# Attention regions taken in pairs: one exponential and one addition over 2048 columns in place of two over 1024, and the row of sums moved to partition 0 before its logarithm

## The chip, the cores and the metric

The kernel runs on the 8 cores of one Trainium2 chip. Every core runs the same program on its own part of the input: core c takes batch c // 2 and one half of that batch's 4096 positions as its 2048 queries. Nothing is exchanged between cores. The time is that of the slowest core, in microseconds (us) on the device; the median of three runs of the kernel before is 5321.38 us (5311.07 to 5322.7).

## The reference

Two steps, each with a residual. The attention weights are not a softmax but an inverse squared distance, normalised by its sum:

```
x: [4, 4096, 1024] fp32, 16 heads of 64
Xn = layernorm(x);  P = Xn @ W_in + b_in -> Q, K, V, G per head
dist = sqrt(max(|Q|^2 + |K|^2 - 2 Q.K, 0))
W = (1e-4 + dist) ** -2;  W = W / (1e-4 + sum(W))
H = G * (W @ V);  x = x + H @ W_out + b_out
x = x + layernorm(x) @ sign(weight).T
```

## The kernel before

Each core goes through four stages: layer norm of all 4096 rows with a transpose into `XnT` (bf16); attention over 16 heads, which takes most of the time; the output projection; a second layer norm and the product with the signs.

**A head of attention.** The 2048 queries are 4 chunks of 512, the 4096 keys 32 tiles of 128. Two key tiles by one query chunk are a *region*: 16 regions make a chunk, 64 a head, 1024 the stage. I number the regions of a head 0 to 63 and call the loop's step for region r *slot r*. Keys lie on the partitions. For a region:

- S: two matmuls give the squared distances `pS` [128, 1024] (`Kaug` and `Qaug` carry two extra rows for the norms), L488, two buffers.
- c1: ScalarE, `Lb = Ln(pS)`, L500. c2: ScalarE, `Eb = Exp(-0.5*Lb + ln(2e-4))`, L505.
- c3: VectorE, `Eb = Lb + Eb`, L510. c4: ScalarE, `wb = Exp(-Eb)` in bf16, L518. This is the weight, up to second order in the small constant.
- A: two matmuls add into `pA` [65, 512], L530; row 64 of it is the sum of weights, since `Vs` has a column of ones.

**The order within a slot.** The program is emitted by a Python loop, and every engine goes through its own list in that order. Slot r emits c1(r), c2(r), c3(r), then S(r+1), then c4(r-1) and A(r-1), at the end of a chunk an *epilogue*, and last a piece of the next head's projection.

**The projection.** `stage_proj` lays out head h+1's projection while head h is attended, and `splice` hands out its 37 groups over the 64 slots, at fixed slots. One group is empty; 24 are *projection groups* of 8 matmuls (L321, or L355 for V) into `pp`, which a VectorE operation then empties; the 8 for V have four transposes and a second VectorE copy behind them. The last 12 are *small groups*: a square on VectorE (L398), one matmul (L406), a copy (L410), and a DMA from POOL's queue. By the rule of `splice` the 24 stand at slots 3, 5, 6, 8, 10, 12, 13, 15, 17, 19, 20, 22, 24, 25, 27, 29, 31, 32, 34, 36, 38, 39, 41 and 43 (V: 24 to 36), the 12 small ones at 44, 46, 48, 50, 51, 53, 55, 57, 58, 60, 62 and 63. In slot 0 `flush_w` puts 8 casts of the next head's weights (L306) into VectorE's list.

**The epilogue** comes after a chunk's last A. Before: copy row 64 of `pA` to SBUF (L543), Ln and Exp of it on ScalarE (L545, L549), copy `pA` (L553), split the reciprocal into two bf16 halves (L556, L558), a DMA that moves them from partition 64 to partition 0 (L563), two matmuls that spread them over 64 partitions (L569, L572), the product with the copy of `pA` (L576), and the product with the gate (L582 or L587).

`Lb`, `Eb` and `pS` have two buffers, `wb` four, `pA` one.

Of the kernel before, what the change touches and what calls it, by code (L numbers as in the profile page):

```python
# [34 lines left out]
def build_nc():  # L35
# [54 lines left out]
    sqscr = salloc("sqscr", [128, D], F32)  # L90
    xst = [salloc(f"xst{i}", [128, D], F32) for i in range(2)]
# [403 lines left out]
    def emit_c12(r):  # L495
# [2 lines left out]
        if r >= 2:
            w.append((s_c3, r - 1))
        st("scalar", lambda e, ps=ps, r=r: e.activation(  # L500
            out=Lb[r % 2][:], in_=pS[ps][:], func=AF.Ln), waits=w, inc=s_c1)
        w = [(s_c1, r + 1)]
        if r >= 2:
            w.append((s_c4, r - 1))
        st("scalar", lambda e, r=r: e.activation(  # L505
            out=Eb[r % 2][:], in_=Lb[r % 2][:], func=AF.Exp, scale=-0.5, bias=LN2EPS),
           waits=w, inc=s_c2)

    def emit_c3(r):
        st("vector", lambda e, r=r: e.tensor_tensor(  # L510
            out=Eb[r % 2][:], in0=Lb[r % 2][:], in1=Eb[r % 2][:], op=ALU.add),
           waits=[(s_c2, r + 1)], inc=s_c3)

    def emit_c4(r):
        w = [(s_c3, r + 1)]
        if r >= 4:
            w.append((s_wcons, 2 * r - 6))
        st("scalar", lambda e, r=r, ws=r % 4: e.activation(  # L518
            out=wb[ws][:], in_=Eb[r % 2][:], func=AF.Exp, scale=-1.0),
           waits=w, inc=s_c4)  # L520
# [15 lines left out]

    def emit_epilogue(r_end):
        nonlocal prev_e4
        h, qc, g = rinfo(r_end)
# [5 lines left out]
        st("scalar", lambda e: e.activation(out=rn64[64:65, 512:1024],  # L545
                                            in_=rn64[64:65, 0:512],
                                            func=AF.Ln, bias=EPS),
           waits=[(s_e0, s_e0.n)], inc=s_rn)
        st("scalar", lambda e: e.activation(out=rn64[64:65, 0:512], in_=rn64[64:65, 512:1024],  # L549
                                            func=AF.Exp, scale=-1.0),  # L550
           waits=[(s_rn, s_rn.n)], inc=s_rn)
# [27 lines left out]
        prev_e4 = s_epi.n
        ec = h // 2  # L580
        if h % 2 == 0:
            st("vector", lambda e, hb=hb, qc=qc, ec=ec: e.tensor_tensor(  # L582
                out=H_ec[ec][0:64, qc * 512:(qc + 1) * 512],
                in0=T1b[:], in1=Gt[hb][:, qc * 512:(qc + 1) * 512], op=ALU.mult),
               waits=[(s_epi, s_epi.n)], inc=s_epi)
        else:
            st("vector", lambda e, hb=hb, qc=qc: e.tensor_tensor(  # L587
                out=Htmp[:], in0=T1b[:], in1=Gt[hb][:, qc * 512:(qc + 1) * 512], op=ALU.mult),
               waits=[(s_epi, s_epi.n), (s_hdma, s_hdma.n)], inc=s_epi)
# [8 lines left out]
    for r in range(NTOT):
# [303 lines left out]
```

How the kernel before makes its waits and increments, by code:

```python
            def run(eng):  # L841
                for waits, fn, inc, inc_n in steps[name]:
                    for (sm, val) in waits:
                        if val > 0:
                            eng.wait_ge(sm.h, val)
                    inst = fn(eng)
                    if inc is not None:
                        inst.then_inc(inc.h, inc_n)
```

## Time and profile before

| | |
|---|---|
| median of three runs | 5321.38 us |
| the profiled execution | 5322.05 us |
| its span on the slowest core (core 2) | 5320.5 us |
| spans of the eight cores | 5290.8 to 5320.5 us |
| mean granted TensorE clock, core 2 | 0.679 of 2.4 GHz |
| busy: TensorE matmuls, ScalarE, VectorE | 3034.6, 3179.4, 2316.6 us |

The span runs from the first to the last instruction of a core; the rest of the execution's time lies around it. Busy times are of one core and overlap between engines, and ScalarE's records overlap a little with each other, because an activation is counted to its end while the next has begun. The clock is granted in two levels, 1.2 and 2.4 GHz (0.50 and 1.00 in the views).

### The profile page before, as it was taken

The numbers are of one execution on the slowest core, as the hardware profiler recorded it, in microseconds if no ns is written. First come the engines' busy times: TensorE is split into PE (matmuls) and PEld (weight loads), VectorE is DVE, ScalarE is ACT, GpSimd is POOL, SyncE is SP. The second block draws the span as 40 slices with busy tenths as digits, with TensorE's granted clock in tenths as the row PEclk, the third lists the DMA queues.
The fourth block names the chain that finished last, engine by engine and source line by source line (L and its number), as shares of the span: only waits on it lengthen the run. The fifth ranks groups of instructions, "written<-read, shape, count | busy, mean of one in ns | idle before, by whom it ended". The sixth has DMA issues, their size and how long they took to land.

```text
span 5320.5 us, 44512 instructions; the slowest of 8 cores (5290.8 to 5320.5 us)
## 1 busy us (share of the span) xinstructions
PE 3034.6 (57%) x8912; PEld 996.8 (19%) x8912; DVE 2316.6 (44%) x2948; ACT 3179.4 (60%) x3345; POOL 145.8 (3%) x300
## 2 busy tenths in 40 slices
PE   1156566555656566665556565666656665655445
PEld 1112121111212121211212121212112121211112
DVE  4434434444444444444443434444444444444354
ACT  2116766666666667676666656676666666678300
POOL 0000000000000000000000000000000000000000
PEclk9976576766757575766667575767667675755567
DMA  2200000000000000000000000000000000000201
GB/s 76 62 8 1 1 9 2 9 1 9 1 9 1 9 2 1 9 1 9 2 9 1 9 2 9 1 1 9 2 9 1 8 2 15 1 1 1 96 24 64
DMA packets 41399, 64.08 MB, mean 12 GB/s; under 512 B 12992, under 2 KB 29376, under 8 KB 40128
## 3 DMA queue, kind: packets, MB, share of 16 engines
q1 hardware_dynamic: 31680, 58.79, 3.5%
q0 software_dynamic: 9472, 2.45, 0.3%
q8 instruction: 99, 1.62, 0.1%
q14 instruction: 148, 1.21, 0.1%
HBM read 50.39 MB, written 8.39 MB: 11 GB/s over the span
## 4 chain that ended last, share of the span: by engine, by line
PE 39%; ACT 23%; issue 20%; DVE 12%; DMA 5%; ACTq 1%; DVEq 1%; SPq 0%; POOLq 0%
PE pp L321 11%; ACT wb L518 9%; ACT Lb L500 9%; PE pA L530 8%; PE pp L355 8%; PE pS L488 6%; DMA Wst<-w_in 2%; DMA rnhl<-rnhl 2%; DVE VTc L362 2%; PE pp L406 1%; ACT Eb L505 1%; PE pS L816 1%; ACTq L845 1%; PE pS L667 1%; DVE k2row L410 1%
## 5 line engine op out<-in xcount | busy, mean ns | idle before, releaser
L500 ACT ACTIVATE Lb<-pS 128x1024 f32<-128x1024 f32 x1024 | 1036.3, 1012 | 1111.4 <-PE pS L488 1109.8
L510 DVE TENSOR_TENSOR Eb<-Lb,Eb 128x1024 f32<-128x1024 f32 x1024 | 1251.7, 1224 | 730.4 <-ACT Eb L505 641.1
L530 PE MATMUL pA<-wb,Vs 128*65 128x512 bf16 x2048 | 881.9, 525 | 1165.5 <-ACT wb L518 1159.4
L505 ACT ACTIVATE Eb<-Lb 128x1024 f32<-128x1024 f32 x1024 | 1081.8, 1056 | 154.9 <-ACT Lb L500 6.9
L518 ACT ACTIVATE wb<-Eb 128x1024 bf16<-128x1024 f32 x1024 | 1065.0, 1040 | 144.6 <-DVE Eb L510 143.8
L488 PE MATMUL pS<-Qaug,Kaug 66*128 66x512 bf16 x2048 | 824.4, 495 | 57.8 <-POOLq L426 56.2
L321 PE MATMUL pp<-XnT,Wbf 128*64 128x512 bf16 x2048 | 705.3, 506 | 39.1 <-DVE Wbf L306 24.4
L530 PEld LDWEIGHTS pA<-wb,Vs 128*65 128x65 bf16 x2048 | 255.0, 126 | 1752.7 <-issue 1712.5
L355 PE MATMUL pp<-XnT,Wbf 128*64 128x512 bf16 x1024 | 410.5, 573 | 1.7 <-DVE Kaug L340 1.0
L321 PEld LDWEIGHTS pp<-XnT,Wbf 128*64 128x64 bf16 x2048 | 264.1, 140 | 462.6 <-issue 388.0
L362 DVE TENSOR_SCALAR VTc<-pp,bin_sb 64x512 bf16<-64x512 f32 x128 | 95.1, 743 | 451.6 <-PE pp L355 451.6
L488 PEld LDWEIGHTS pS<-Qaug,Kaug 66*128 66x128 bf16 x2048 | 192.5, 112 | 460.7 <-issue 400.8
L569 PE MATMUL pA<-rnhl,ones_rowb 1*64 1x512 bf16 x64 | 38.5, 601 | 412.1 <-DMA rnhl<-rnhl 412.1
L340 DVE TENSOR_SCALAR Kaug<-pp,bin_sb 64x512 bf16<-64x512 f32 x128 | 95.5, 746 | 368.8 <-PE pp L321 368.8
L410 DVE CAST k2row<-pp 1x512 bf16<-1x512 f32 x192 | 130.3, 679 | 207.4 <-PE pp L406 207.4
L355 PEld LDWEIGHTS pp<-XnT,Wbf 128*64 128x64 bf16 x1024 | 146.9, 155 | 250.6 <-issue 235.2
L545 ACT ACTIVATE rn<-rn 1x512 f32<-1x512 f32 x64 | 40.0, 625 | 223.5 <-DVE rn L543 223.5
L225 PE MATMUL pT<-c_identb,xnf 128*128 128x128 bf16 x256 | 32.4, 307 | 198.2 <-DVE xnf L213 198.2
L576 DVE TENSOR_TENSOR T1b<-A_sb,pA 64x512 f32<-64x512 f32 x64 | 43.5, 679 | 224.2 <-PE pA L572 224.2
L331 DVE TENSOR_SCALAR Qaug<-pp,bin_sb 64x512 bf16<-64x512 f32 x64 | 47.6, 743 | 214.7 <-PE pp L321 214.7
L384 DVE TENSOR_SCALAR Gt<-pp,bin_sb 64x512 bf16<-64x512 f32 x64 | 47.7, 746 | 182.8 <-PE pp L321 182.8
L371 PE MATMUL pT<-c_identb,VTc 64*128 64x64 bf16 x512 | 35.2, 188 | 150.9 <-DVE VTc L362 150.9
(87 smaller groups left out, 1350.6 us busy)
## 6 DMA issues: line engine op xcount, KB each, us to landing
xst<-x SPq DMA_DIRECT2D x32, 512.0 KB, 3.7
Wst<-w_in SPq DMA_DIRECT2D x128, 128.0 KB, 2.2
XT<-xT SPq DMA_DIRECT2D x8, 1024.0 KB, 18.7
y<-XT SPq DMA_DIRECT2D x32, 256.0 KB, 2.1
xst<-w_out SPq DMA_DIRECT2D x8, 512.0 KB, 4.2
xst<-w_ffn SPq DMA_DIRECT2D x8, 512.0 KB, 3.6
Kaug<-k2row POOLq DMA_DIRECT2D x128, 1.0 KB, 1.5
H<-Htmp POOLq DMA_DIRECT2D x32, 64.0 KB, 1.9
```

What stands on the lines that cost most here:

```text
L321: return e.matmul(pp[0:64, :], Wbf[hb][:, c * 256 + cols0:c * 256 + cols0 + 64], XnT[:, c * SLEN + n * 512:c * SLEN + (n + 1) * 512], star ...
L340: return e.tensor_scalar(out=Kaug[hb][0:64, n * 512:(n + 1) * 512], in0=pp[0:64, :], scalar1=bin_sb[64:128, 2 * h:2 * h + 1], scalar2=None ...
L355: return e.matmul(pp[0:64, :], Wbf[hb][:, c * 256 + 128:c * 256 + 192], XnT[:, c * SLEN + n * 512:c * SLEN + (n + 1) * 512], start=(c == 0 ...
L362: return e.tensor_scalar(out=VTc[sl][:], in0=pp[0:64, :], scalar1=bin_sb[0:64, 2 * h + 1:2 * h + 2], scalar2=None, op0=ALU.add)
L406: return e.matmul(pp[0:1, :], scol[0:64, :], KQsq[sl][:], start=True, stop=True)
L410: return e.tensor_copy(out=k2row[sl][:], in_=pp[0:1, :])
L488: st("tensor", lambda e, hb=hb, qc=qc, stile=stile, ps=ps, k=k: e.matmul(pS[ps][:, k * 512:(k + 1) * 512], Kaug[hb][:, stile * 128:(stile ...
L500: st("scalar", lambda e, ps=ps, r=r: e.activation(out=Lb[r % 2][:], in_=pS[ps][:], func=AF.Ln), waits=w, inc=s_c1)
L505: st("scalar", lambda e, r=r: e.activation(out=Eb[r % 2][:], in_=Lb[r % 2][:], func=AF.Exp, scale=-0.5, bias=LN2EPS), waits=w, inc=s_c2)
L510: st("vector", lambda e, r=r: e.tensor_tensor(out=Eb[r % 2][:], in0=Lb[r % 2][:], in1=Eb[r % 2][:], op=ALU.add), waits=[(s_c2, r + 1)], in ...
L518: st("scalar", lambda e, r=r, ws=r % 4: e.activation(out=wb[ws][:], in_=Eb[r % 2][:], func=AF.Exp, scale=-1.0), waits=w, inc=s_c4)
L530: st("tensor", lambda e, hb=hb, stile=stile, ws=r % 4, k=k: e.matmul(pA[0:65, :], Vs[hb][:, stile * 65:stile * 65 + 65], wb[ws][:, k * 512 ...
```

## The change

Regions are taken in pairs; s is the number of a pair (regions 2s and 2s+1).

- c1 stays per region, into one half of an `Lb` of 2048 columns. c2, c3 and c4 are emitted once a pair, over 2048 columns. c2 writes a bf16 `Eb` that has one buffer (it was fp32 with two), and c3 writes its fp32 sum over `Lb`. `wb` has two buffers of 2048 columns in place of four of 1024.
- An odd slot r = 2s+1 emits c1(r), c2(s), c3(s), S(r+1). An even slot r = 2s emits c1(r), S(r+1), c4(s-1), and then all four matmuls of pair s-1. The pieces of the projection keep their slots.
- The epilogue copies `pA` first, then a DMA moves its row 64 to partition 0, and Ln, Exp and the split are done there.
- The staging buffers of the layer norm are freed behind it; W_out and the second weight get staging buffers of their own, whose loads wait for the last S and for the end of the output projection.

The core of the diff:

```diff
-    Lb = [salloc(f"Lb{i}", [128, 1024], F32, side="right") for i in range(2)]
-    Eb = [salloc(f"Eb{i}", [128, 1024], F32, side="right") for i in range(2)]
-    wb = [salloc(f"wb{i}", [128, 1024], BF16, side="right") for i in range(4)]
+    Lb = [salloc(f"Lb{i}", [128, 2048], F32, side="right") for i in range(2)]
+    Eb = salloc("Eb0", [128, 2048], BF16, side="right")
+    wb = [salloc(f"wb{i}", [128, 2048], BF16, side="right") for i in range(2)]
...
+    def emit_c2(s):
+        w = [(s_c1, 2 * s + 2)]
+        if s >= 1:
+            w.append((s_c3, s))
+        st("scalar", lambda e, s=s: e.activation(
+            out=Eb[:], in_=Lb[s % 2][:], func=AF.Exp, scale=-0.5, bias=LN2EPS),
            waits=w, inc=s_c2)
...
+    def emit_c3(s):
+        st("vector", lambda e, s=s: e.tensor_tensor(
+            out=Lb[s % 2][:], in0=Lb[s % 2][:], in1=Eb[:], op=ALU.add),
+           waits=[(s_c2, s + 1)], inc=s_c3)
...
-        st("vector", lambda e: e.tensor_copy(out=rn64[64:65, 0:512], in_=pA[64:65, :]),
-           waits=[(s_wcons, 2 * (r_end + 1)), (s_rn, max(0, s_rn.n - 2))], inc=s_e0)
...
+        st("gpsimd", lambda e, asl=asl: e.dma_start(out=rsrow[:], in_=A_sb[asl][64:65, :]),
+           waits=[(s_e1, e1n), (s_rn, s_rn.n)], inc=s_rsd, inc_n=16)
+        rsn = s_rsd.n
+        st("scalar", lambda e: e.activation(out=rlrow[:], in_=rsrow[:], func=AF.Ln, bias=EPS),
+           waits=[(s_rsd, rsn)], inc=s_rn)
...
-        st("gpsimd", lambda e: e.dma_start(out=rnhl[0:1, :], in_=rnhl[64:65, :]),
-           waits=[(s_epi, spl), (s_bc, s_bc.n)], inc=s_rsd, inc_n=16)
...
-        emit_c12(r)
-        emit_c3(r)
+        emit_c1(r)
+        if r % 2 == 1:
+            emit_c2(r // 2)
+            emit_c3(r // 2)
...
-        if r >= 1:
-            emit_c4(r - 1)
-            emit_A(r - 1)
+        if r % 2 == 0 and r >= 2:
+            s = r // 2
+            emit_c4(s - 1)
+            emit_A(2 * s - 2)
+            emit_A(2 * s - 1)
...
-        st("sync", lambda e, oc=oc, sl=sl: e.dma_start(out=xst[sl][:], in_=wffn_h[oc * 128:(oc + 1) * 128, :]),
-           waits=[(s_sg, max(0, s_sg.n - 1)), (s_wo, WO_DONE)], inc=s_xld[sl], inc_n=16)
+        st("sync", lambda e, oc=oc, sl=sl: e.dma_start(out=wst3[sl][:], in_=wffn_h[oc * 128:(oc + 1) * 128, :]),
+           waits=[(s_sg, max(0, s_sg.n - 1)), (s_x1, X1_DONE)], inc=s_xld[sl], inc_n=16)
```

How the lists move. ScalarE, two regions in the middle of a chunk, before (`Lb` is c1, `Eb` c2, `wb` c4):

```order
L500 ACTIVATE Lb<-pS 128x1024
L505 ACTIVATE Eb<-Lb 128x1024
L518 ACTIVATE wb<-Eb 128x1024
L500 ACTIVATE Lb<-pS 128x1024
L505 ACTIVATE Eb<-Lb 128x1024
L518 ACTIVATE wb<-Eb 128x1024
L500 ACTIVATE Lb<-pS 128x1024
```

and the same place after:

```order
L503 ACTIVATE Lb<-pS 128x1024
L511 ACTIVATE Eb<-Lb 128x2048
L503 ACTIVATE Lb<-pS 128x1024
L524 ACTIVATE wb<-Lb 128x2048
L503 ACTIVATE Lb<-pS 128x1024
L511 ACTIVATE Eb<-Lb 128x2048
```

Three instructions stood between c2 of a region and its own c4: the c4 of the region before, the next c1 and the next c2. Now one stands there, a c1.

VectorE around the projection groups of slots 8 and 10, before (L340 empties `pp`, L510 is c3):

```order
L510 TENSOR_TENSOR Eb<-Lb,Eb 128x1024 x2
L340 TENSOR_SCALAR Kaug<-pp,bin_sb 64x512
L510 TENSOR_TENSOR Eb<-Lb,Eb 128x1024 x2
L340 TENSOR_SCALAR Kaug<-pp,bin_sb 64x512
L510 TENSOR_TENSOR Eb<-Lb,Eb 128x1024
```

and after (L342 and L516):

```order
L516 TENSOR_TENSOR Lb<-Lb,Eb 128x2048
L342 TENSOR_SCALAR Kaug<-pp,bin_sb 64x512
L516 TENSOR_TENSOR Lb<-Lb,Eb 128x2048
L342 TENSOR_SCALAR Kaug<-pp,bin_sb 64x512
L516 TENSOR_TENSOR Lb<-Lb,Eb 128x2048
```

An L342 of an even slot stands ahead of the c3 of the pair that the next slot finishes, as before an L340 stood ahead of the next region's c3.

TensorE at the projection groups of slot 19 and slot 20, before (L488 S, L530 A, L321 projection):

```order
L488 MATMUL pS<-Qaug,Kaug 128x512 x2
L530 MATMUL pA<-wb,Vs 65x512 x2
L321 MATMUL pp<-XnT,Wbf 64x512 x8
L488 MATMUL pS<-Qaug,Kaug 128x512 x2
L530 MATMUL pA<-wb,Vs 65x512 x2
L321 MATMUL pp<-XnT,Wbf 64x512 x8
L488 MATMUL pS<-Qaug,Kaug 128x512 x2
```

and after (L490 S, L537 A, L323 projection):

```order
L490 MATMUL pS<-Qaug,Kaug 128x512 x2
L323 MATMUL pp<-XnT,Wbf 64x512 x8
L490 MATMUL pS<-Qaug,Kaug 128x512 x2
L537 MATMUL pA<-wb,Vs 65x512 x4
L323 MATMUL pp<-XnT,Wbf 64x512 x8
L490 MATMUL pS<-Qaug,Kaug 128x512 x4
```

A group of an odd slot now lies between two S, one of an even slot directly behind the four A.

## Rows read from the trace of the kernel before

**Rows 1.** The page: busy us of each engine (share of the span), instructions.

```profile
PE 3034.6 (57%) x8912; PEld 996.8 (19%) x8912; DVE 2316.6 (44%) x2948; ACT 3179.4 (60%) x3345; POOL 145.8 (3%) x300
```

**Rows 2.** The page: the chain that ended last, by engine.

```profile
PE 39%; ACT 23%; issue 20%; DVE 12%; DMA 5%; ACTq 1%; DVEq 1%; SPq 0%; POOLq 0%
```

**Rows 3.** Groups by form: busy and mean, then idle before it and releasers.

```profile
L510 DVE TENSOR_TENSOR Eb<-Lb,Eb 128x1024 f32<-128x1024 f32 x1024 | 1251.7, 1224 | 730.4 <-ACT Eb L505 641.1 <-DVE k2row L410 45.6 <-DVE Vs L378 33.5
```

**Rows 4.** Timeline, last head, one region: start, duration, line, operation [idle before].

```profile
4807.18 1.04 ACT L518 ACTIVATE wb<-Eb 128x1024 bf16<-128x1024 f32 x1
...
4808.13 1.00 ACT L500 ACTIVATE Lb<-pS 128x1024 f32<-128x1024 f32 x1
...
4809.28 1.06 ACT L505 ACTIVATE Eb<-Lb 128x1024 f32<-128x1024 f32 x1
...
4810.24 1.04 ACT L518 ACTIVATE wb<-Eb 128x1024 bf16<-128x1024 f32 x1
4810.44 1.23 DVE L510 TENSOR_TENSOR Eb<-Lb,Eb 128x1024 f32<-128x1024 f32 x1 [1.83 <-ACT Eb L505]
...
4811.43 1.03 PE L530 MATMUL pA<-wb,Vs 128*65 128x512 bf16 x2 [1.18 <-ACT wb L518]
```

**Rows 5.** Groups by form: operations over 512 columns.

```profile
L576 DVE TENSOR_TENSOR T1b<-A_sb,pA 64x512 f32<-64x512 f32 x64 | 43.5, 679 | 224.2 <-PE pA L572 224.2
...
L545 ACT ACTIVATE rn<-rn 1x512 f32<-1x512 f32 x64 | 40.0, 625 | 223.5 <-DVE rn L543 223.5
...
L587 DVE TENSOR_TENSOR Htmp<-T1b,Gt 64x512 bf16<-64x512 f32 x32 | 21.9, 684 | 5.5 <-DVE T1b L576 5.4
```

**Rows 6.** Timeline, middle head: projection groups, and the VectorE work behind a V group.

```profile
2739.35 1.91 PE L321 MATMUL pp<-XnT,Wbf 128*64 128x512 bf16 x8
...
2749.30 3.62 PE L321 MATMUL pp<-XnT,Wbf 128*64 128x512 bf16 x8
...
2850.44 0.74 DVE L362 TENSOR_SCALAR VTc<-pp,bin_sb 64x512 bf16<-64x512 f32 x1 [4.49 <-PE pp L355]
...
2852.39 1.23 DVE L510 TENSOR_TENSOR Eb<-Lb,Eb 128x1024 f32<-128x1024 f32 x1 [0.27 <-DVE Vs L378]
```

**Rows 7.** Busy time by stretch: with projection groups; the last head without.

```profile
2800.00:2840.00 40.00, 29.95 (x90) 10.69 (x89) 14.24 (x16) 26.41 (x27) 0.00 (x0) 0.72 0.00 1
...
4786.00:4976.00 190.00, 108.03 (x228) 30.82 (x228) 79.83 (x74) 166.31 (x173) 3.07 (x6) 0.50 0.01 1
```

**Rows 8.** Timeline: an epilogue in the last head.

```profile
4813.30 1.04 ACT L518 ACTIVATE wb<-Eb 128x1024 bf16<-128x1024 f32 x1
...
4818.51 0.68 DVE L558 TENSOR_TENSOR rnhl<-rn,rnhl 1x512 bf16<-1x512 f32 x1
...
4821.55 0.60 PE L569 MATMUL pA<-rnhl,ones_rowb 1*64 1x512 bf16 x1 [6.03 <-DMA rnhl<-rnhl]
...
4823.54 0.68 DVE L587 TENSOR_TENSOR Htmp<-T1b,Gt 64x512 bf16<-64x512 f32 x1 [0.17 <-DVE T1b L576]
...
4825.83 1.04 ACT L518 ACTIVATE wb<-Eb 128x1024 bf16<-128x1024 f32 x1
```

**Rows 9.** Timeline: end of an epilogue and of the weight casts, head start.

```profile
2714.21 0.68 DVE L587 TENSOR_TENSOR Htmp<-T1b,Gt 64x512 bf16<-64x512 f32 x1 [0.17 <-DVE T1b L576]
...
2725.25 2.36 DVE L510 TENSOR_TENSOR Eb<-Lb,Eb 128x1024 f32<-128x1024 f32 x2 [0.27 <-DVE Wbf L306]
```

**Rows 10.** Timeline: last small group of a head, next head's first S.

```profile
2697.04 0.68 DVE L410 CAST k2row<-pp 1x512 bf16<-1x512 f32 x1 [1.01 <-PE pp L406]
...
2700.40 1.86 PE L488 MATMUL pS<-Qaug,Kaug 66*128 66x512 bf16 x4 [3.53 <-POOLq L426]
```

**Rows 11.** Timeline of ScalarE: c4 of region 63, one head and the next.

```profile
2703.97 1.04 ACT L518 ACTIVATE wb<-Eb 128x1024 bf16<-128x1024 f32 x1
...
3000.29 1.04 ACT L518 ACTIVATE wb<-Eb 128x1024 bf16<-128x1024 f32 x1
```

**Rows 12.** The page: DMA issues, KB each, us to landing.

```profile
xst<-w_ffn SPq DMA_DIRECT2D x8, 512.0 KB, 3.6
```

More of the change, by code:

```diff
@@ L89, in build_nc @@
     lnrows = salloc("lnrows", [128, 8], F32)
-    sqscr = salloc("sqscr", [128, D], F32)
-    xst = [salloc(f"xst{i}", [128, D], F32) for i in range(2)]
+    sqscr = salloc("sqscr", [128, D], F32, side="right")
+    xst = [salloc(f"xst{i}", [128, D], F32, side="right") for i in range(2)]
     XnT = salloc("XnT", [128, NCH * SLEN], BF16)
@@ L493, in emit_S, with emit_c1, emit_c4 @@
                waits=w, inc=s_peS)
[L495 removed]
+    def emit_c1(r):
+        s = r // 2
         ps = r % 2
         w = [(s_peS, 2 * r + 2)]
[L498 to L506, printed above, removed]
[L507 to L519 removed]
+        if s >= 2:
+            w.append((s_c4, s - 1))
+        st("scalar", lambda e, ps=ps, s=s, r=r: e.activation(
+            out=Lb[s % 2][:, (r % 2) * 1024:(r % 2) * 1024 + 1024],
+            in_=pS[ps][:], func=AF.Ln), waits=w, inc=s_c1)
+    def emit_c2(s):
[4 more added lines that the diff above has]
+            out=Eb[:], in_=Lb[s % 2][:], func=AF.Exp, scale=-0.5, bias=LN2EPS),
+           waits=w, inc=s_c2)
+    def emit_c3(s):
+        st("vector", lambda e, s=s: e.tensor_tensor(
+            out=Lb[s % 2][:], in0=Lb[s % 2][:], in1=Eb[:], op=ALU.add),
+           waits=[(s_c2, s + 1)], inc=s_c3)
+    def emit_c4(s):
+        w = [(s_c3, s + 1)]
+        if s >= 2:
+            w.append((s_wcons, 4 * s - 4))
+        st("scalar", lambda e, s=s: e.activation(
+            out=wb[s % 2][:], in_=Lb[s % 2][:], func=AF.Exp, scale=-1.0),
            waits=w, inc=s_c4)
@@ L542, in emit_epilogue @@
         asl = n_epi % 2
-        st("vector", lambda e: e.tensor_copy(out=rn64[64:65, 0:512], in_=pA[64:65, :]),
-           waits=[(s_wcons, 2 * (r_end + 1)), (s_rn, max(0, s_rn.n - 2))], inc=s_e0)
[L545 to L550, printed above, removed]
+        st("vector", lambda e, asl=asl: e.tensor_copy(out=A_sb[asl][:], in_=pA[0:65, :]),
+           waits=[(s_wcons, 2 * (r_end + 1)), (s_epi, max(0, s_epi.n - 5)),
+                  (s_rsd, max(0, s_rsd.n - 16))], inc=s_e1)
@@ L637, in build_nc @@
     sfree("XnT")
+    wst2 = [salloc(f"wst2_{i}", [128, D], F32, side="right") for i in range(2)]
     Wout_bf = salloc("Wout_bf", [128, 8 * D], BF16, side="right")
@@ L680, in build_nc @@
     X1_DONE = s_x1.n
-    sfree("Wout_bf")
+    sfree("Wout_bf", "wst2_1", "wst2_0")
     sfree("H7", "H6", "H5", "H4", "H3", "H2", "H1", "H0")
     signWT = salloc("signWT", [128, 8 * D], BF16, side="right")
+    wst3 = [salloc(f"wst3_{i}", [128, D], F32, side="right") for i in range(2)]
+    sq2 = salloc("sq2", [128, 512], F32, side="right")
     x1n_bf = salloc("x1n_bf", [128, NCH * TOWN], BF16, side="right")
```

58 lines of the change are left out of this document (30 added, 28 removed).

## The prediction, made blind

> **What bounds the kernel now.** I read the page's busy times first, to see whether an engine is full. None is: ScalarE is busy for 60% of the span and TensorE for 57% [rows 1]. Then the chain that ended last: TensorE has 39% of it, ScalarE 23% [rows 2]. So work is handed back and forth in attention, and the price of an edit is that of the cycle it stands in. The groups by form come next: c3 on VectorE takes 1.224 us and the engine waits another 730.4 us in all for c2, so c3 has slack [rows 3].
>
> The timeline of the last head, which has no projection, shows the plain cycle. ScalarE never pauses: c4 to c1 0.95 us from start to start, c1 to c2 1.15 (it needs the result before it), c2 to c4 0.96, so 3.06 us a region and 6.12 for two [rows 4]. c3 runs from 4810.44 to 4811.67 under ScalarE's next instructions. TensorE's A starts 0.15 us after c4 ends. In the other 15 heads ScalarE also waits at c1 for S, because a projection group, 1.91 us at the high clock or 3.62 at the low one [rows 6], stands in TensorE's list between an A and the next S. The granted clock is 0.72 in a stretch with groups and 0.50 in the last head [rows 7]: by its two levels, 44% of the former's time at 2.4 GHz. One whole head, from c4 of a region 63 to the next head's, takes 3000.29 - 2703.97 = 296.3 us [rows 11].
>
> **Part 1: wider operations.** ScalarE: 512 columns take 0.625 us [rows 5] and 1024 take 1.04 [rows 4], so 0.83 for each further 1024. A c4 over 2048 holds the engine for 0.96 + 0.85 = 1.81 us, and a c2 lasts 1.06 + 0.85 = 1.91 to its end. ScalarE's own work for a pair would be 1.81 + 1.15 + 1.81 + 0.96 = 5.73, less than 6.12: that is the gain on offer, 0.4 us a pair.
>
> The Trainium skill (ScalarE: Activation LUTs, What ACT_TABLE_LOAD costs) gives about 1.99 us for 2048 columns with a pointer bias, and by it both wide activations would be 0.08 longer, 82 us over 512 pairs. Its formula gives 1.13 us at 1024 columns where c2 takes 1.06 [rows 4]; I keep the rows.
>
> VectorE: c3 over 512 columns would be 0.68 (an fp32 product, or one with a bf16 input, 0.679 and 0.684 [rows 5]), over 1024 it is 1.22 [rows 3]. So 0.54 for each 512, and c3 over 2048 takes 2.30. The bf16 `Eb` brings nothing by these rows.
>
> Now the order. Between c2(s) and c4(s) only a c1 is left to cover c3. From a start of c4: 1.81 to c1, 1.15 to c2, 1.91 to its end, 0.10 until c3, 2.30, and 0.14 until the next c4 starts, 7.4 us. A plain pair goes from 6.1 to **7.4**: the wait for c3 costs more than the width saves.
>
> **Part 2: pairs with projection groups.** I count from c4's start and say low and high for the clock. A starts at 2.05; four A hold TensorE for 1.75 or 0.95, S 0.86 or 0.45, a group 3.43 or 1.91.
>
> - *Group only in the odd slot* (9 pairs outside the special places below, 3 of them V). TensorE's round is A, S, group, S = 6.9 low, under 7.4, so 7.4 at either clock. A V group holds TensorE 1.6 us longer while VectorE and the transposes follow: 8.5 low, 7.4 high.
> - *Group only in the even slot* (7 pairs, 2 of V). It stands behind the four A, and VectorE's list has its evacuation ahead of the next c3, so c3 waits for it: 2.05 + 1.75 + 3.43 + 0.4 + 0.74 (evacuation, as L362 [rows 6]), c3 2.30, 0.14 gives 10.8 low; 8.4 high. For V, c3 starts 1.95 after the evacuation's start instead of 0.75 (2850.44 to 2852.39 [rows 6]): 12.0 and 9.6.
> - *In both* (3 pairs, 1 of V): the same chain, 10.8 or 8.4; for V TensorE's round is the longer at the low clock, 13.5, else 9.6.
>
> These 19 pairs sum to 6 x 7.4 + 3 x 8.5 + 5 x 10.8 + 2 x 12.0 + 2 x 10.8 + 13.5 = 183 us low and 154 high. Of 8 pairs with small groups or nothing, 5 have a small group in the even slot, whose copy delays c3 by 0.5: 62 us in all.
>
> **Part 3: the epilogue.** The DMA takes 2.36 us from the split's end (4819.19) to the matmul (4821.55) [rows 8]. It used to run while ScalarE did c1, c2 and c4 of the next regions. Now Ln waits for it at the head of ScalarE's list, and c1, c2, c4 queue behind. From c4's start: A ends at 3.95, copy of `pA` 4.8, DMA 7.15, Ln and Exp 8.5, the split 9.85, matmuls and both products 12.7 (2.67 from 4821.55 to 4824.22 [rows 8]), c3 of the next pair behind them in VectorE's list 15.0, c4 15.1. Before, the same two regions took 12.5 (4813.30 to 4825.83): +2.6. With the groups that the slots add: 15.1 at slot 16, 17.4 at slot 48 (a small group), and 20.5 low or 17.5 high at slot 32 (V groups at 31 and 32).
>
> **Part 4: the seams of a head.** At slot 0 the casts follow the epilogue; from the gate product's end to c3 takes 2725.25 - 2714.89 = 10.4 [rows 9], and it stays: 12.7 + 10.4 + 2.3 + 0.14 = 25.5. At slots 62 and 63, c3 of 2048 columns stands ahead of the last small group, whose copy, DMA and POOL step bring S 2.7 us after the copy's end [rows 10]; then c1 and only then c4: 14.8.
>
> **Sum.** A head with projection: 154 to 183, + 62, + special places 90.3 to 93.2, so 306.5 (all high) to 338.1 (all low), against 296.3: +10.2 to +41.8. Over 15 heads +153 to +627. The last head: 27 plain pairs x 1.3 + 3 epilogues x 2.6 = +43. The load of the second weight now starts only with its stage, +4 (one landing, 3.6 [rows 12]); the start and the last pair +2. The W_out load still starts ahead of the last epilogue, and that epilogue hides it: nothing; uncovered it would be 4 as well. In all +202 to +676. TensorE now rests longer in a round (in an even pair from about 8.3 to 12.9 at the low clock), so I take a little over half of the way to the low end, 0.58, against the 0.56 that 0.72 means in [rows 7]: +477, and 5322.05 + 477 = 5799, **5800 us**. The profiled run is 0.7 us from the median, so nothing is corrected.
>
> **Rivals.**
>
> *All rounds at the low clock.* The stretch without groups is at 0.50 though ScalarE is full [rows 7], and rounds with groups get longer rests. For it: each even round has a gap of over 4 us. Against it: four A, a group and two S, 14 matmuls in a row, are as long a run as before, and before it lifted the clock. Time: 5322 + 676 = 5998. The Trainium skill (TensorE: Matmul & The Clock Gate, What's actually happening) has the low level as the default, released only by activity; by that rule these gaps give the low end too. Chance 0.11.
>
> *All rounds at the high clock.* If the longer runs hold the clock up: 5322 + 202 = 5524. Chance 0.04; [rows 7] speaks against it.
>
> *c3 is quick.* The place is between c2 and c4, where its 2.30 is read from narrower fp32 rows. Were the bf16 operand to double the rate (1.22 us), each of 15 x 27 + 32 rounds would lose 1.1: 5800 - 480 = 5320, no change. With c3 under c1's 1.0 us, the saving of the width comes through and it goes to about 5800 - 437 x 1.3 = 5230, faster. So it decides at 1.2 us. Against it stands L587, with a bf16 input, at 0.684 beside 0.679 [rows 5]. Chance 0.04 in all, half each.
>
> *The projection absorbs the wait.* Where ScalarE waited for TensorE anyway, c3 may hide under that. I count this in the odd slots already. If evacuations of even slots didn't stand ahead of c3, those 10 rounds would end at about 9.3 low instead of 10.8: 15 x 15 = 220 less, 5580. Against it is the list itself. Chance 0.03.
>
> **How the numbers follow.** Mixed clock, my sum: 0.78, nearly all of it within 5640 to 5960. All low 0.11, all high 0.04, quick c3 0.04, absorbed 0.03. The range 5640 to 6000 takes in the all-low case (5998) and leaves out 5524, 5580 and the quick c3 (0.11) and the edges of mine (some 0.07): under 2 in 10 outside. About 0.2% is what the measurement of this kernel can tell from no change. Faster by more: 0.03 (quick c3, and what I overlooked); within: 0.02; slower: 0.95.
>
> **What the profile after would show.** In the last head, c4 every 7.4 us, a c3 of 2.30, and ScalarE waiting 1.4 us before each c4 for VectorE; a group "c4 waits for c3" of some 700 us or more, where c3's waits for c2 are no loss. In even slots with a group, c3 starting right at the evacuation's end. In the epilogue, Ln waiting for a DMA, 64 times, and 15 us between c4s. A granted clock of 0.6 to 0.7 over the span. A c3 under 1.3 us, or c4 at 6 us distance, would show me wrong; c4 at 7.4 in the last head with a total far from 5800 would put the error in the clock or the even slots.

## The result, and the profile after

The changed kernel takes 5931.21 us (median of 8 runs), the kernel before 5321.78 beside it: ratio 1.1147, 95% interval 1.1135 to 1.1159, so 609 us slower. I had forecast 5800, in a range of 5640 to 6000. The direction, the mechanism and the plain round (7.42 us for a forecast 7.4) came out. Two terms of the sum were too kind: the share of the low clock in the rounds with a projection group in an even slot, and the length of a head before.

The page of the changed kernel: span, busy us by engine, then the chain by engine and line. They answer to [rows 1, 2].

```profile
span 5929.6 us, 40289 instructions; the slowest of 8 cores (5912.6 to 5929.6 us)
...
PE 3069.1 (52%) x8912; PEld 1036.7 (17%) x8912; DVE 2192.5 (37%) x2372; ACT 3081.7 (52%) x2321; POOL 145.7 (2%) x300
...
PE 29%; DVE 27%; ACT 23%; issue 15%; DMA 5%; DVEq 1%; ACTq 1%; SPq 0%; POOLq 0%
DVE Lb L516 16%; ACT wb L524 11%; PE pA L537 10%; PE pp L323 7%; ACT Eb L511 6%; PE pp L357 4%; ACT Lb L503 3%; PE pp L408 2%; DMA Wst<-w_in 2%; DMA rsrow<-A_sb 2%; PE pS L490 2%; DVE k2row L412 2%; DVE VTc L364 1%; PE pS L826 1%; PE pS L675 1%
```

Every busy sum but TensorE's went down, and the time went up by 11%. VectorE's share of the chain went from 12% to 27%. Of these 27 points, 16 are c3 (L516), a line that the chain before didn't name. The groups by form (busy and mean, then idle before it and who ended it), against [rows 3]:

```profile
L516 DVE TENSOR_TENSOR Lb<-Lb,Eb 128x2048 f32<-128x2048 f32 x512 | 1172.7, 2291 | 894.0 <-ACT Eb L511 843.2 <-DVE k2row L412 26.6 <-DVE Vs L380 17.6
...
L524 ACT ACTIVATE wb<-Lb 128x2048 bf16<-128x2048 f32 x512 | 977.5, 1909 | 901.9 <-DVE Lb L516 901.9
```

c3 takes 2.291 us (2.30 forecast) and c4 1.909; c4 waits 901.9 us in all for c3, where before it waited 143.8 for it.

The timeline of a plain round in the last head, against [rows 4] (start, duration, line, operation, idle before):

```profile
5348.52 1.91 ACT L524 ACTIVATE wb<-Lb 128x2048 bf16<-128x2048 f32 x1 [1.45 <-DVE Lb L516]
5350.34 1.01 ACT L503 ACTIVATE Lb<-pS 128x1024 f32<-128x1024 f32 x1
5350.57 1.89 PE L537 MATMUL pA<-wb,Vs 128*65 128x512 bf16 x4 [3.82 <-ACT wb L524]
5351.49 1.91 ACT L511 ACTIVATE Eb<-Lb 128x2048 bf16<-128x2048 f32 x1
5352.25 1.91 PE L490 MATMUL pS<-Qaug,Kaug 66*128 66x512 bf16 x4
5353.46 1.02 ACT L503 ACTIVATE Lb<-pS 128x1024 f32<-128x1024 f32 x1
5353.50 2.29 DVE L516 TENSOR_TENSOR Lb<-Lb,Eb 128x2048 f32<-128x2048 f32 x1 [5.13 <-ACT Eb L511]
5355.94 1.91 ACT L524 ACTIVATE wb<-Lb 128x2048 bf16<-128x2048 f32 x1 [1.45 <-DVE Lb L516]
```

From c4 to c4 7.42 us; follow c2's end (5353.40) to c3's start, its end (5355.79) and c4. One c1 lies under it, and ScalarE and TensorE stand still for the rest. Now an even slot with a Q group (slot 6), against [rows 6]:

```profile
3036.44 1.91 ACT L524 ACTIVATE wb<-Lb 128x2048 bf16<-128x2048 f32 x1 [1.63 <-DVE Lb L516]
...
3040.31 3.62 PE L323 MATMUL pp<-XnT,Wbf 128*64 128x512 bf16 x8
3043.87 1.04 PE L490 MATMUL pS<-Qaug,Kaug 66*128 66x512 bf16 x4
3044.04 0.74 DVE L333 TENSOR_SCALAR Qaug<-pp,bin_sb 64x512 bf16<-64x512 f32 x1 [7.10 <-PE pp L323]
3044.62 1.02 ACT L503 ACTIVATE Lb<-pS 128x1024 f32<-128x1024 f32 x1 [3.31 <-PE pS L490]
3044.71 2.27 DVE L516 TENSOR_TENSOR Lb<-Lb,Eb 128x2048 f32<-128x2048 f32 x1
3047.13 1.91 ACT L524 ACTIVATE wb<-Lb 128x2048 bf16<-128x2048 f32 x1 [1.49 <-DVE Lb L516]
```

c3 starts as the evacuation ends, and the round takes 10.69. The group delays a second thing as well: the S behind it, and so the c1 that stands ahead of c4 in ScalarE's list. That c1 waits 3.31 us and ends at 3045.64, c3 at 3046.98. c3 is the last to arrive, but only by 1.3 us. The group runs at the low clock (3.62 us for 8 matmuls); the four S right behind it take 1.04 and so run at the high one; then TensorE rests. A stretch of three such rounds (columns as in [rows 7]) shows why its mean clock tells little:

```profile
3036.44:3068.11 31.67, 18.68 (x48) 6.48 (x48) 9.42 (x7) 17.27 (x13) 0.00 (x0) 0.67 0.00 1
```

0.67 would mean a third of the time at 2.4 GHz, but hardly any of a group's matmuls got it: the three groups take 3.62, 3.41 and 3.29 us. Over all 15 heads with a projection, none of the 165 groups in even slots took 2.0 us or less (3.31 on the mean); of the 195 in odd slots, half did (2.56 on the mean).

A label ahead of the prediction is wrong: by the trace the groups of slots 6 and 8 are Q groups (emptied by L333) and K groups (L342) begin at slot 10, so VectorE's lists that I gave as those around slots 8 and 10 are those around slots 10 and 12. The order that they show is the same.

### The profile page after: what moved, and what is told of

The parts are those of the page before. It is cut to its first block, busy times and chain, and to the rows that moved or that the text cites. A ratio compares the mean times of both kernels' runs of the same rounds, so it can differ in the third digit from the quotient of the medians.

```text
span 5929.6 us, 40289 instructions; the slowest of 8 cores (5912.6 to 5929.6 us)
## 1 busy us (share of the span) xinstructions
PE 3069.1 (52%) x8912; PEld 1036.7 (17%) x8912; DVE 2192.5 (37%) x2372; ACT 3081.7 (52%) x2321; POOL 145.7 (2%) x300
## 4 chain that ended last, share of the span: by engine, by line
PE 29%; DVE 27%; ACT 23%; issue 15%; DMA 5%; DVEq 1%; ACTq 1%; SPq 0%; POOLq 0%
DVE Lb L516 16%; ACT wb L524 11%; PE pA L537 10%; PE pp L323 7%; ACT Eb L511 6%; PE pp L357 4%; ACT Lb L503 3%; PE pp L408 2%; DMA Wst<-w_in 2%; DMA rsrow<-A_sb 2%; PE pS L490 2%; DVE k2row L412 2%; DVE VTc L364 1%; PE pS L826 1%; PE pS L675 1%
## 5 line engine op out<-in xcount | busy, mean ns | idle before, releaser
L537 PE MATMUL pA<-wb,Vs 128*65 128x512 bf16 x2048 | 866.1, 569 | 1482.5 <-ACT wb L524 1477.9
L516 DVE TENSOR_TENSOR Lb<-Lb,Eb 128x2048 f32<-128x2048 f32 x512 | 1172.7, 2291 | 894.0 <-ACT Eb L511 843.2
L524 ACT ACTIVATE wb<-Lb 128x2048 bf16<-128x2048 f32 x512 | 977.5, 1909 | 901.9 <-DVE Lb L516 901.9
L511 ACT ACTIVATE Eb<-Lb 128x2048 bf16<-128x2048 f32 x512 | 977.8, 1910 | 75.0
L490 PE MATMUL pS<-Qaug,Kaug 66*128 66x512 bf16 x2048 | 800.6, 507 | 57.8 <-POOLq L428 57.2
L323 PE MATMUL pp<-XnT,Wbf 128*64 128x512 bf16 x2048 | 741.1, 527 | 50.3 <-DVE Wbf L308 24.7
L537 PEld LDWEIGHTS pA<-wb,Vs 128*65 128x65 bf16 x2048 | 290.8, 143 | 1983.6 <-issue 1958.4
L323 PEld LDWEIGHTS pp<-XnT,Wbf 128*64 128x64 bf16 x2048 | 275.4, 146 | 529.6 <-issue 472.2
L357 PE MATMUL pp<-XnT,Wbf 128*64 128x512 bf16 x1024 | 354.2, 509 | 1.7 <-DVE Kaug L342 1.0
L490 PEld LDWEIGHTS pS<-Qaug,Kaug 66*128 66x128 bf16 x2048 | 196.9, 114 | 495.1 <-issue 443.4
L342 DVE TENSOR_SCALAR Kaug<-pp,bin_sb 64x512 bf16<-64x512 f32 x128 | 95.5, 746 | 466.6 <-PE pp L323 464.9
L557 ACT ACTIVATE rlrow<-rsrow 1x512 f32<-1x512 f32 x64 | 40.2, 628 | 326.5 <-DMA rsrow<-A_sb 326.5
L408 PE MATMUL pp<-KQsq,ones_col 64*1 64x512 bf16 x128 | 74.1, 579 | 245.0 <-DVE KQsq L400 245.0
L550 DVE COPY A_sb<-pA 65x512 f32<-65x512 f32 x64 | 44.0, 687 | 306.7 <-PE pA L537 306.7
L333 DVE TENSOR_SCALAR Qaug<-pp,bin_sb 64x512 bf16<-64x512 f32 x64 | 47.4, 741 | 242.3 <-PE pp L323 242.3
```

The lines of the kernel that those rows point to most:

```text
L323: return e.matmul(pp[0:64, :], Wbf[hb][:, c * 256 + cols0:c * 256 + cols0 + 64], XnT[:, c * SLEN + n * 512:c * SLEN + (n + 1) * 512], star ...
L342: return e.tensor_scalar(out=Kaug[hb][0:64, n * 512:(n + 1) * 512], in0=pp[0:64, :], scalar1=bin_sb[64:128, 2 * h:2 * h + 1], scalar2=None ...
L357: return e.matmul(pp[0:64, :], Wbf[hb][:, c * 256 + 128:c * 256 + 192], XnT[:, c * SLEN + n * 512:c * SLEN + (n + 1) * 512], start=(c == 0 ...
L408: return e.matmul(pp[0:1, :], scol[0:64, :], KQsq[sl][:], start=True, stop=True)
L490: st("tensor", lambda e, hb=hb, qc=qc, stile=stile, ps=ps, k=k: e.matmul(pS[ps][:, k * 512:(k + 1) * 512], Kaug[hb][:, stile * 128:(stile ...
L511: st("scalar", lambda e, s=s: e.activation(out=Eb[:], in_=Lb[s % 2][:], func=AF.Exp, scale=-0.5, bias=LN2EPS), waits=w, inc=s_c2)
```

## The experiments

Each ran with the kernel before on the same chip; times are medians, ratios are to the kernel before. What e1, e2 and e4 give back overlaps, since they shorten the same rounds: it can't be added up. A *round* is the time from one c4 to the next.

| run | us | ratio (95% interval) |
|---|---|---|
| e1, halves of 1024 in the changed order | 5392.28 | 1.0128 (1.0113 to 1.0143) |
| e2, all of c3 in bf16 | 5348.57 | 1.0045 (1.003 to 1.0061) |
| e3, the old epilogue | 5933.23 | 1.1151 (1.1133 to 1.117) |
| e4, groups in odd slots only | 5502.69 | 1.0345 (1.0324 to 1.0367) |
| e5, c4 later and S earlier | 4635.79 | 0.87 (0.8675 to 0.8726) |
| e6, before with S two regions ahead | 5013.65 | 0.9411 (0.9391 to 0.9431) |
| e7, c4 later, S as it was | 5882.91 | 1.1054 (1.1028 to 1.108) |
| e8, e5 in halves of 1024 | 4580.73 | 0.8609 (0.8584 to 0.8635) |
| e9, e5 with the old epilogue | 4632.98 | 0.8712 (0.8683 to 0.8742) |

**e1: the order of the change without its width.**

```diff
-        st("vector", lambda e, s=s: e.tensor_tensor(
-            out=Lb[s % 2][:], in0=Lb[s % 2][:], in1=Eb[:], op=ALU.add),
-           waits=[(s_c2, s + 1)], inc=s_c3)
+        for j in range(2):
+            st("vector", lambda e, s=s, j=j: e.tensor_tensor(
+                out=Lb[s % 2][:, j * 1024:(j + 1) * 1024], in0=Lb[s % 2][:, j * 1024:(j + 1) * 1024],
+                in1=Eb[:, j * 1024:(j + 1) * 1024], op=ALU.add),
+               waits=[(s_c2, 2 * s + 1 + j)], inc=s_c3)
```

(c2 and c4 alike.) 

> The changed kernel with its order kept, but c2, c3 and c4 each cut into two operations over 1024 columns. Theory 1 (the width exposes c3: only one c1 of 1.0 us covers a 2.29 us addition): with halves, the first half's c3 runs under the second half's c2, so a plain pair goes from 7.42 to about 6.0 us, even rounds from 10.6 to about 9.5, the epilogue from 15.1 to 14; about 1.2 us on 437 rounds, some 5930 - 500 = 5430 us. ScalarE's wait for c3 (901.9 us) all but vanishes in the last head. Rival (the order loses it, because c4 stands one c1 behind c2 whatever the width): less than 100 us back, above 5830.

539 us of the 609 come back. Timeline of its last head:

```profile
4956.82 2.00 ACT L512 ACTIVATE Eb<-Lb 128x1024 bf16<-128x1024 f32 x2
4957.85 1.91 PE L490 MATMUL pS<-Qaug,Kaug 66*128 66x512 bf16 x4
4957.98 2.36 DVE L519 TENSOR_TENSOR Lb<-Lb,Eb 128x1024 f32<-128x1024 f32 x2 [3.59 <-ACT Eb L512]
4959.06 1.02 ACT L503 ACTIVATE Lb<-pS 128x1024 f32<-128x1024 f32 x1 [0.23 <-PE pS L490]
4959.98 1.99 ACT L529 ACTIVATE wb<-Lb 128x1024 bf16<-128x1024 f32 x2
```

The first c3 starts after half of c2, c4 follows c1 at once, and a round takes 5.95. The theory of the width stands, its rival (under 100 us back) falls. In halves the new order is still 1.3% slower than the kernel before.

**e2: c3 over 2048 columns, but short.**

```diff
-    Lb = [salloc(f"Lb{i}", [128, 2048], F32, side="right") for i in range(2)]
+    Lb = [salloc(f"Lb{i}", [128, 2048], BF16, side="right") for i in range(2)]
+    Lo = [salloc(f"Lo{i}", [128, 2048], BF16, side="right") for i in range(2)]
...
-            out=Lb[s % 2][:], in0=Lb[s % 2][:], in1=Eb[:], op=ALU.add),
+            out=Lo[s % 2][:], in0=Lb[s % 2][:], in1=Eb[:], op=ALU.add),
```

(c3 also waits for the c4 that read `Lo` before, and c4 reads `Lo`.) 

> The changed kernel with Lb in bf16 and the sum in a bf16 tile of its own, so that all operands of c3 are in 2 bytes (coarser numbers; all work is done). c3 should fall from 2.29 us to about 1.2, as the product of two bf16 tiles over 512 columns took 0.41 against 0.68. Theory 1: c3's length is in every round's chain, so 437 rounds lose 1.07 us each: about 5460 us, plain pair 6.35. Rival (with projection groups TensorE and its low clock set the round, c3 only stands beside): the last head and the eight group-free pairs gain, 27 + 15 x 8 rounds, about 150 us: 5780.

583 us come back, more than the 470 expected. In its last head a round takes 6.42, the expected 1 us less; c2, now with a bf16 input, stays at 1.91. The excess has two sources. The expectation counted 437 rounds and left out those at epilogues and at the seams of heads, which gave 93 us. And the 150 rounds with an even group gave 1.47 us each where c3 itself got 1.07 shorter, 60 us more; the other rounds gave a little less than 1.07. Slots 6, 8 and 10 of one head took 9.62, 8.59 and 8.44 us; the same three in the changed kernel took 10.69, 10.49 and 10.49. From these rounds:

```profile
2742.15 3.62 PE L324 MATMUL pp<-XnT,Wbf 128*64 128x512 bf16 x8
...
2746.55 1.21 DVE L517 TENSOR_TENSOR Lo<-Lb,Eb 128x2048 bf16<-128x2048 bf16 x1
...
2749.96 1.89 PE L538 MATMUL pA<-wb,Vs 128*65 128x512 bf16 x4 [2.91 <-ACT wb L525]
...
2751.77 2.59 PE L324 MATMUL pp<-XnT,Wbf 128*64 128x512 bf16 x8
...
2758.55 1.02 PE L538 MATMUL pA<-wb,Vs 128*65 128x512 bf16 x4 [3.21 <-ACT wb L525]
2759.50 3.17 PE L324 MATMUL pp<-XnT,Wbf 128*64 128x512 bf16 x8
```

With c3 at 1.21 here TensorE rests about 3 us before an A, not 4.3. The three groups take 3.62, 2.59 and 3.17, where the changed kernel's took 3.62, 3.41 and 3.29, and the four A ahead of the third take 1.02, not 1.89. The first of the three rounds gains 1.07, c3's own part; the other two gain 1.90 and 2.05. So the wait for c3 costs twice: by itself, and, in most of these rounds, by a lower clock for the work behind it. That the shorter rest is what raised the clock is inferred from the two going together; no run changed the rest alone.

**e3: the epilogue.** The edit puts the old epilogue back into the changed kernel; of it, the DMA:

```diff
-        st("gpsimd", lambda e, asl=asl: e.dma_start(out=rsrow[:], in_=A_sb[asl][64:65, :]),
+        st("gpsimd", lambda e: e.dma_start(out=rnhl[0:1, :], in_=rnhl[64:65, :]),
```

> The changed kernel with the epilogue of the kernel before: Ln and Exp on partition 64, the DMA behind the split. Theory 1: the 2.6 us that an epilogue lost are lost because the next pair's c3 stands in VectorE's list behind the two products, which end at the same time in either order; so 15.07 us between c4s stays and the time too, 5931 within 0.2%. Rival (the step as I predicted it in words: Ln waiting for the DMA at the head of ScalarE's list is what costs): 64 x 2.4 = 150 us back, 5780.

5933 against 5931. The DMA in front of Ln costs nothing here. In the changed kernel's trace, from the c4 before an epilogue to the c4 behind it:

```profile
5378.20 1.91 ACT L524 ACTIVATE wb<-Lb 128x2048 bf16<-128x2048 f32 x1 [1.45 <-DVE Lb L516]
...
5385.28 0.63 ACT L557 ACTIVATE rlrow<-rsrow 1x512 f32<-1x512 f32 x1 [5.16 <-DMA rsrow<-A_sb]
...
5387.68 1.91 ACT L511 ACTIVATE Eb<-Lb 128x2048 bf16<-128x2048 f32 x1
...
5390.23 0.68 DVE L589 TENSOR_TENSOR Htmp<-T1b,Gt 64x512 bf16<-64x512 f32 x1 [0.17 <-DVE T1b L578]
...
5390.84 2.28 DVE L516 TENSOR_TENSOR Lb<-Lb,Eb 128x2048 f32<-128x2048 f32 x1
5393.27 1.91 ACT L524 ACTIVATE wb<-Lb 128x2048 bf16<-128x2048 f32 x1 [1.85 <-DVE Lb L516]
```

15.07 us, as forecast; in e3 the same stretch takes 15.03. Ln waits 5.16 for the DMA, and c2 queues behind it. But c2 ends at 5389.59 and c3 starts only at 5390.84, behind the gate product in VectorE's list. So it costs nothing that c1 and c2 stand behind the waiting Ln. The DMA itself does lie on the way to the products, and hence to c3, in both orders: ahead of Ln here, behind the split in e3.

**e4: the groups' slots.**

```diff
-        splice(slot_in_head + 1, NQC * NREG)
+        if r % 2 == 1:
+            splice(slot_in_head + 1, NQC * NREG)
```

> The changed kernel with all projection groups in odd slots (an even slot's group moves one slot on). Theory 2 (in an even slot the group's evacuation stands in VectorE's list ahead of the next c3): rounds with an even group fall from 10.6 to 7.4 us (8.5 to 8.7 with V), while the few odd slots that now hold two groups take 10.5; about 20 to 25 us a head, 5930 - 340 = 5590. Rival (the groups cost TensorE's time at the low clock wherever they stand): within 60 us of 5931. The granted clock over stretches with groups tells too: if the rests made it low, it rises.

429 us come back, 70% of the loss and more than the 340 expected, with c3 as long as ever. Rounds with one group in the odd slot take 7.42 or 7.43, and those behind a slot that now holds two between 8.7 and 10.7 (V groups up to 13.0). The place of the groups was a large part of the price.

The edit doesn't isolate the theory, though, because it moves two things. An even group's evacuation stood ahead of the awaited c3 in VectorE's list, and the group itself stood ahead of an S in TensorE's, for which the c1 ahead of c4 waited (3.31 us in the rows of slot 6 above). In the changed kernel's trace, c4 could have started behind its c1 on the mean 1.6 us earlier in the 150 rounds with an even group, 240 us in all. That bounds what the evacuation's order alone can cost there, while these rounds got 488 us shorter in e4 (those behind the doubled slots got longer). The rest must be the place of S and the clock, which e4 doesn't separate: the mean of all 360 groups went from 2.90 to 2.48 us, and the core's granted clock from 0.654 to 0.687.

**e5: the cover restored, at full width.** c4(s-1) and its four A move behind c2(s), and both S of the next pair ahead of these A:

```diff
         if r % 2 == 1:
+            s = r // 2
+            emit_c2(s)
+            emit_c3(s)
+            if r + 1 < NTOT and slot_in_head != NH - 1:
+                emit_S(r + 1)
+                emit_S(r + 2)
+            if s >= 1:
+                emit_c4(s - 1)
+                emit_A(2 * s - 2)
+                emit_A(2 * s - 1)
...
```

> The changed kernel with its width, but c4(s-1) and the four A of pair s-1 moved behind c2(s) in the odd slot, and both S of the next pair ahead of these A. Theory 1: c3(s-1) then has c4(s-2), two c1 and a c2 to hide under, and no S waits behind an A or a group. A plain pair: two c1, c2, c4 and two dependent starts, about 5.9 us instead of 7.42 (before: 6.12); rounds with one group TensorE's own work, 6.9 at the low clock; a head about 275 us instead of 331, the whole about 5060 us, faster than both. Rival (the lookahead was no limit, TensorE's low clock and the epilogues are): between 5400 and 5900.

The edit also puts the weight casts into slot 1 instead of slot 0. 4636 us, 13% below the kernel before, and 424 below what I expected. Its last head:

```profile
4214.58 1.89 ACT L524 ACTIVATE wb<-Lb 128x2048 bf16<-128x2048 f32 x1
4214.77 2.29 DVE L516 TENSOR_TENSOR Lb<-Lb,Eb 128x2048 f32<-128x2048 f32 x1 [3.60 <-ACT Eb L511]
4216.56 1.94 ACT L503 ACTIVATE Lb<-pS 128x1024 f32<-128x1024 f32 x2
...
4218.65 1.91 ACT L511 ACTIVATE Eb<-Lb 128x2048 bf16<-128x2048 f32 x1
4220.47 1.90 ACT L524 ACTIVATE wb<-Lb 128x2048 bf16<-128x2048 f32 x1
```

c3 of pair s runs under c4(s-1) and the first of two c1, ScalarE never pauses, and a round takes 5.89 us. Of the 37 groups' rounds many take 5.89 too. I had taken TensorE's low-clock work, 6.9, for their floor; but more of the groups themselves got the high clock, 8 matmuls in 1.91 us:

```profile
2677.20 1.91 PE L357 MATMUL pp<-XnT,Wbf 128*64 128x512 bf16 x8
2683.16 1.91 PE L357 MATMUL pp<-XnT,Wbf 128*64 128x512 bf16 x8
```

54% of the 360 projection groups take 2.0 us or less here, 28% in the changed kernel. The core's mean granted clock is 0.710, the changed kernel's 0.654. Of the 1305 us by which attention got shorter, some 400 lie in the rounds at epilogues and seams (an epilogue's round in the last head takes 12.19 where it took 15.07). How much of the 424 comes from the clock and how much from there I didn't separate.

**e7: one half of e5.** c4 and the A move (and the casts, as in e5), S stays.

```diff
-        if r % 2 == 0 and r >= 2:
+        if r % 2 == 1 and r >= 3:
             s = r // 2
             emit_c4(s - 1)
```

> One part of e5_deep alone: c4(s-1) and the four A move behind c2(s) in the odd slot, but S keeps its place (S(r+1) in slot r). Theory: covering c3 is not enough, since S of the next pair's second region now stands behind the four A. From c4's start: A 2.05 to 3.8, S 4.7, c1 4.9 to 6.1, c2 1.8, c4 at 7.9: a plain pair about 7.7 to 7.9 us at the low clock, where the changed kernel has 7.42, with TensorE (S) and not c3 as the last to arrive. Even groups no longer stand ahead of the c3 that is awaited, but every group in an odd slot stands ahead of an S: 5700 to 6000 us. Rival (c3's cover alone is what was missing): below 5300.

5883 us, within the 5700 to 6000 expected: of the 1295 us that e5 gains on the changed kernel, this half alone gains 48. In the last head a round takes 7.92, and the second c1 waits for S, which now stands behind four A:

```profile
5319.23 1.89 PE L537 MATMUL pA<-wb,Vs 128*65 128x512 bf16 x4 [4.32 <-ACT wb L524]
5320.91 1.91 PE L490 MATMUL pS<-Qaug,Kaug 66*128 66x512 bf16 x4
5322.12 1.02 ACT L503 ACTIVATE Lb<-pS 128x1024 f32<-128x1024 f32 x1 [1.92 <-PE pS L490]
```

In the other heads, rounds with a group in the even slot alone fell from 10.8 to 7.0 us on the mean, and those with one in the odd slot alone rose from 7.6 to 11.7. With c3 under ScalarE's work but S behind A, the wait has only changed its place. The other half alone, S earlier with c4 left where it was, I didn't run on the changed kernel.

**e6: only S earlier, in the kernel before.**

```diff
-        if r + 1 < NTOT and not nxt_head_start:
-            emit_S(r + 1)
+        if r + 2 < NTOT and slot_in_head < NH - 2:
+            emit_S(r + 2)
```

> The kernel before with one edit: slot r emits S(r+2) instead of S(r+1), ahead of A(r-1) (at a head's end both wait for the projection). It tells whether the loss of the kernel before was the short reach of S and not the width. Theory 2: a projection group is then hidden behind two regions of ScalarE's work; regions with one group in two cost TensorE's 6.9 us a pair at the low clock instead of 8.9, about 20 us a head: about 5000 us. Rival (the granted clock falls as TensorE rests less evenly, or the epilogues hold all): above 5250.

5014 us for about 5000 expected, 5.9% less by one moved call (and both S of a new head's first pair given out together). The short reach of S held 5.9% of the kernel before, more than the 0.4 us a pair, 205 us in all, that the width had on offer.

**e8: what the width is worth.** e5's order with e1's halves.

> e5_deep with c2, c3 and c4 cut into halves of 1024 columns again. It prices the width itself where nothing waits for c3. ScalarE's own work for a pair is then 6.1 us instead of the 5.89 that e5 shows. Theory: ScalarE sets the pace of plain rounds, so 0.17 to 0.23 us on some 300 to 437 rounds is lost, 50 to 100 us, part of it given back at the epilogues, where the first half's c3 and c4 come sooner: 4640 to 4740 us. Rival (the width is worth nothing or harm in any order): below 4630.

4581 us, 55 less than e5, where I had expected 4640 to 4740: the rival came out, and the width brings nothing even in the order that hides it. (The two ran on different chips; the intervals of their ratios, 0.8584 to 0.8635 and 0.8675 to 0.8726, don't meet.) Two c2 of 1024 take 2.00 us from first start to last end, one of 2048 takes 1.91. That is the saving. But a c2 over 2048 must wait for the c1 just ahead of it, and a half needs only the one before: a round is 5.81 us in halves and 5.89 wide. Over some 437 rounds these 0.08 make 35 of the 55 us; the rest I didn't trace. This is the fastest version that I ran.

**e9: e5 with the old epilogue.**

> e5_deep with the epilogue of the kernel before (DMA behind the split). In the changed kernel the two were the same, because c3 stood behind the products in VectorE's list. Here c3(s) of the next pair is done before c4 needs it. Theory: Ln no longer waits about 5 us for the DMA with c1, c1, c2, c4 behind it, ScalarE gets on 2.4 us sooner, and only A waits for the products: 1 to 2 us on 64 epilogues, 60 to 130 us, 4510 to 4580. Rival (the products, hence A, end at the same time in both, so nothing): 4636 within 0.5%.

4633 against 4636, no difference; the 60 to 130 us expected didn't come. In the last head the two rounds at an epilogue take 10.15 + 6.60 us where e5's take 12.19 + 5.89, so 1.3 is gained there. In the other heads the round behind gives it all back: the rounds of slots 16 and 18 take 19.5 together on the mean (e5: 19.3), those of 48 and 50 take 19.3 (19.4), those of 32 and 34 even 25.0 (24.1). In one of them a group (3.62 us) and the next S stand in TensorE's list behind the epilogue's matmuls, which wait 6.32 us for the DMA, and c1 waits 3.61 us for that S.

## Why the prediction was right, point by point, and where it was off

- **c3 exposed.** Right: 2.291 for 2.30, c4 to c4 7.42 for 7.4. e1 and e2 give 539 and 583 of 609 us back by shortening what is exposed.
- **Odd and even slots.** The order was right: odd rounds of one head took 7.42 to 7.45 (8.70 for one of the V groups), even ones 10.4 to 10.8 (with V groups 11.0 to 11.8, where I had 12.0 and, for the slot with two, 13.5). e4 confirms with 429 us that the even slots cost this much. The cause that I gave, the evacuation ahead of c3, is only the last of two waits there: alone it explains at most 240 us, and the S behind the group was next. My rival "absorbed" had it so, with 9.3 us a round and 220 us.
- **The share of the clock in the even rounds: too kind.** The step was "0.58 of the way to the low end", from the mean clock of a stretch. The 19 pairs of the head from 2996.72 took 177.0 us, 0.79 of the way from 154 to 183, as the even rounds lay near the low end (the five with a single Q or K group took 53.0 us together, where I had 42 at the high clock and 54 at the low one). A mean clock over time counts the rests too, and behind even groups the high level came mostly when the group was nearly over. A head took (5310.91 - 678.95) / 14 = 330.9 us on the mean, against my 324.8: 6.1 x 15 = 91 us.
- **The head before: mis-sized.** I measured one head, 296.3 us [rows 11]. The mean of 14, from the c4 of region 63 at 651.84 to that at 4757.94, is 293.3: 3.0 x 15 = 45 us. The two terms make 136, and 5931 - 5800 is 131. That they fit so closely is in part luck, because smaller errors cancel: the first head lost 22 us where the next fourteen lost 38 each, the last one 48 for 43, and the stages around attention 13 for 6.
- **The epilogue.** The size was right (15.07 for 15.1; 17.38 for 17.4 at slot 48; 19.31 at slot 32, between 17.5 and 20.5), the reason given first was not. I wrote that the cost was Ln waiting for the DMA at the head of ScalarE's list, with c1, c2 and c4 behind it. e3 takes that wait away and gains nothing; what held is the clause on c3 behind the products in VectorE's list.
- **The seams.** 24.85 for 25.5 at a head's start, 14.65 for 14.8 at its end.
- **The second weight's load.** Its first activation waits for it now: it starts 3.54 us after the last transposed copy of the stage before (5692.14 after 5688.60), where it started 0.09 after it, so +3.4 for +4.
- **The rivals.** The quick c3 fell at 2.291. All-low (5998) was nearer than I gave it credit for: it held for the even slots, though half of the groups in odd slots still got the high clock (V rounds of 7.42 and 7.43 beside 8.70).
- **Fixed costs.** The wide operations came out (1.910 for 1.91 at c2). I priced the width's gain at 0.4 us a pair. e8 against e5 shows it below zero (5.89 wide, 5.81 in halves) once the wait of c2 for the last c1 is counted, which I had in the sum for after (1.15 instead of 0.96) but didn't weigh against halves.

## What to carry to other kernels

Before merging operations to save fixed costs, look at what ran under them: a longer link in a chain across engines needs as much more work between its producer and its consumer, and cutting the operation in two, so that its consumer can start on the first half, gave 539 of 609 us back here without touching the order. When engines hand work around in a circle, first widen the distance between producer and consumer in each engine's list (here S one region earlier, 5.9%; S earlier and c4 later by a pair, 13%), and only then weigh instruction widths. And weigh a clock by the durations of the matmuls that matter, not by its mean over a stretch with rests.

## What the runs showed of the hardware that I had not expected

- With a 1.1 us shorter c3 projection groups got faster too: in slot 8 of one head 2.59 us instead of 3.41 for 8 matmuls of 512 columns, over all 360 groups 2.61 instead of 2.90. The mean granted clock was 0.654 in the changed kernel, 0.695 in e2, 0.710 in e5, 0.711 in e8. Shorter waits elsewhere and a higher clock went together in these runs. It isn't the total time alone: e7, at 5883 us, had 0.674.
- The high clock often came with the last matmuls of a burst and was spent on a rest: a group at 3.62, the four S behind it at 1.04. Behind the groups of slots 6, 8, 10, 20 and 22, 75 in the trace, the four S took at most 1.1 us in 69 cases.
- The addition over 2048 columns took 2.291 us with one input in bf16 and the other input and the output in fp32; with all three in bf16 it took 1.224.
